# A block of mamba, mixture of experts and attention on eight cores: fillers and PSUM norms at the second attention batch, the last expert step split by expert and summed by token

## The chip, the cores and the metric

One Trainium2 chip, all eight cores. Each core works on two of the 16 batches, from its own copy of the weights, and no core waits for another. The time is the device time in microseconds of the slowest core. An execution of the profiler gives the rows below. Engines are named as in the profile: PE is TensorE, DVE VectorE, ACT ScalarE, POOL GpSimd, SP SyncE; PEld is TensorE loading weights, and SPq SyncE issuing a DMA.

## The reference

```
x = x + mamba(layernorm(x))             # x: 16 batches of 256 tokens, 128 wide
x = x + ffn(layernorm(x))               # expert pass 1
x = x + attn(layernorm(x))
x = x + ffn(layernorm(x))               # expert pass 2

attn: Xn = layernorm(X); Q, K, V, G = split(Xn @ W_in.T + b_in)      # 16 heads of 8
      W = (1e-4 + sqrt(max(|q|^2 + |k|^2 - 2 q.k, 0))) ** -2          # 256 x 256 for each head
      W = W / (1e-4 + sum(W)); out = X + (G * (W @ V)) @ W_out.T + b_out
ffn:  scores = sigmoid(x @ gate_w.T); the 8 of 16 experts with the highest scores + bias
      c = 2.826 * scores / sum of the chosen, 0 for the others
      y = sum over e of c[e] * (silu(x @ w_gate[e].T) * (x @ w_up[e].T)) @ w_down[e].T
          + (silu(x @ shared_gate.T) * (x @ shared_up.T)) @ shared_down.T
```

All in float32; the expert and the score products run as sums of fp16 halves (high and low).

## The kernel before

Each engine has one program, written out by hand in the order in which it runs; they meet by semaphores alone. Tokens of a batch are two tiles (`TT = 2`) of 128.

**Passes of the experts.** `j` counts them: 0 and 1 are the first pass of the core's two batches, 2 and 3 the second. Each has `STEPS = 9` steps: step 0 is the shared expert, steps 1 to 8 two experts each. A step `s` on TensorE is `up` (L844, three fp16 matmuls of 256 columns for gate and up of each expert) and, three steps late, `down` (L859, into `y_ps`). Between them ScalarE takes `silu` (L893), VectorE multiplies with the coefficients (`hidden`: `cu` at L945 or L936, then `h` at L948 or L939), ScalarE takes the high half of `h` (`upper_h`, L899) and GpSimd the low half (`lower_h`, L919). `up` of a step waits for `h` of the step two before it. `h` lies in a ring of four.

The coefficients of each token stand across the partitions. `spread_c` (L679, L683) writes them to HBM and loads them back to all partitions, four experts (512 KB) to a load. In passes 1 to 3 steps 1 to `PICKED = 3` do not wait for that: `pick_c` (L740) brings them from `c16` with a 0/1 matrix on TensorE, two matmuls a step. GpSimd makes that matrix during the second mamba batch (`make_pick`, L663, L665). The end of a pass is `read_y` (L910, ScalarE copies y), `transpose_y` (L881), `update` (L954, VectorE) and, for the second pass, one store of 128 KB by SyncE (L689).

**Attention.** `FIRST` and `SECOND` are the two batches. The front of a batch is: norm, `transpose_z` (L1075), `read_zT`, `project` (L1081, float32), `read_qkvg` (L1112), the halves of q and k (`upper`, `lower` L1131, `repeat_upper` L1034 on GpSimd), their squared norms (`sum_squares` L1135, `squared_norms` L1140, L1142, L1145, through the SBUF tile `norms`), `transpose_qk` (L1091), `read_qkT`. Then 16 scores (L1182), 16 distances (L1190 on VectorE, in the first batch L1195 on ScalarE for every fourth), and on ScalarE by four heads a root (L1206), later log (L1210) and power (L1215). Roots and logs use different tables of ScalarE, so there is a load of a table in between. `weigh` (L1228) multiplies the powers with the values. `residual` (L1020 to L1028, GpSimd) adds the residual and the output's bias.

The front of the first batch runs inside steps 3 to 8 of pass 1: GpSimd does the low half of step 3, the residual, the low halves of steps 4 and 5, `repeat_upper`, the low half of 6, 7, 8. TensorE does `down` of step 6 right before `transpose_qk`, `down` of step 7 after the score of head 7 and that of step 8 after head 10. Between the last score of the first batch and `transpose_z(SECOND)` TensorE has nothing to do. `mamba.stay_busy` (L352) issues matmuls whose result nobody reads, the fillers.

## Time and profile before

| what | us |
|---|---|
| median of 3 runs (226.86 to 227.09) | 227.0 |
| profiled execution, its own time | 227.6 |
| its span on the slowest core (core 1) | 225.8 |
| spans of cores 0, 2, 3, 4, 5, 6, 7 | 224.6, 224.2, 223.7, 224.8, 224.7, 224.0, 225.1 |
| busy on core 1: PE, DVE, ACT, POOL | 180.7, 171.0, 160.3, 132.3 |

The span runs from the first to the last instruction of a core; the profiled execution's own time has 1.8 us more around it. Rows of the timeline give the start, the duration, the engine, the line, what is written and read, and in brackets the idle time of the engine just before, with what ended it. All times are on the clock of that one execution, from the start of the core's span.

### The profile page before, as it was taken

The page shows a single profiled execution, that of the slowest core. Times are in us where ns is not written, and L with a number is a line of the kernel's source. Part 1 is how long each engine was busy: PE and PEld are TensorE (multiplying, and loading weights), DVE is VectorE, ACT ScalarE, POOL GpSimd, SP SyncE. Part 2 cuts the span into 40 slices and gives each one's busy share as a digit, 9 for nine tenths or more (in the row PEclk, how much of TensorE's full clock was granted, in tenths as well). Part 3 has the DMA queues.
Part 4 walks back from the last instruction along what each step waited for, and adds up shares of the span by engine and source line. Part 5 has one row for each costly group of instructions (what it writes and reads, how often), then busy time and mean ns, then how long its engine had stood idle before and what let it go on. Part 6 is the DMA issues. An engine that isn't in the chain of part 4 may idle for free.

```text
span 225.8 us, 3555 instructions; the slowest of 8 cores (223.7 to 225.8 us)
## 1 busy us (share of the span) xinstructions
PE 180.7 (80%) x1278; PEld 124.9 (55%) x1278; DVE 171.0 (76%) x309; ACT 160.3 (71%) x251; POOL 132.3 (59%) x165
## 2 busy tenths in 40 slices
PE   6878639777887899999997665689478889889892
PEld 6746413444554469777765222533376468767771
DVE  4679799999999988684878972868652799586560
ACT  2677998898484744655653999999899954655550
POOL 4592999889999985958894307400001035644461
PEclk9999996999999999999999855967889999999997
DMA  5828994820000840007200000000000034004600
GB/s 75 200 79 155 284 274 143 272 97 0 0 3 14 185 176 3 0 3 194 89 0 3 1 0 1 0 3 0 0 0 3 4 93 189 3 0 75 232 0 23
DMA packets 7075, 16.24 MB, mean 72 GB/s; under 512 B 1185, under 2 KB 3090, under 8 KB 7058
## 3 DMA queue, kind: packets, MB, share of 16 engines
q1 hardware_dynamic: 7058, 16.02, 25.9%
q8 instruction: 10, 0.16, 0.3%
q14 instruction: 7, 0.06, 0.1%
HBM read 15.66 MB, written 0.36 MB: 71 GB/s over the span
## 4 chain that ended last, share of the span: by engine, by line
DVE 27%; PE 24%; issue 14%; ACT 14%; DMA 11%; POOL 8%; POOLq 1%; SPq 1%; DVEq 0%
PE pair L844 9%; DVE m_h L591 8%; DVE a_d L1190 5%; DMA m_b_sb<-b_rows 4%; PE bank L859 4%; ACT a_d L1210 3%; ACT a_d L1215 3%; DMA e_c<-mix 3%; DVE m_hc L598 3%; POOL e_h_lo L919 3%; DVE e_cu L945 2%; DMA mw_small<-w_small 2%; PE bank L1182 2%; PE pair L1228 2%; PE pair L1081 2%
## 5 line engine op out<-in xcount | busy, mean ns | idle before, releaser
L919 POOL TENSOR_TENSOR e_h_lo<-e_h,e_h_hi 128x512 f16<-128x512 f32 (+1 forms) x36 | 39.8, 1109 | 38.6 <-ACT e_h_hi L899 38.4
L338 POOL TENSOR_TENSOR m_h<-m_b_sb,m_dx 128x512 f32<-128x512 f32 x30 | 39.4, 1344 | 5.7 <-DMA m_b_sb<-b_rows 4.8
L844 PE MATMUL pair<-e_x_hi,ew_gate_up_hi 128*128 128x256 f16 x136 | 37.2, 274 | 2.2 <-DVE e_h L948 1.0
L844 PE MATMUL pair<-e_x_hi,ew_gate_up_lo 128*128 128x256 f16 x136 | 37.1, 273 | 0.0
L844 PE MATMUL pair<-e_x_lo,ew_gate_up_hi 128*128 128x256 f16 x136 | 37.1, 273 | 0.0
L591 DVE TENSOR_TENSOR_SCAN m_h<-pair,m_h 128x1024 f32<-128x1024 f32 x14 | 31.9, 2280 | 1.2 <-POOL m_h L338 1.2
L416 PE MATMUL bank<-m_hc,const_ident 128*128 128x512 f32 x56 | 28.0, 625 | 0.0
L506 ACT ACTIVATE pair<-m_delta,mw_small 128x255 f32<-128x255 f32 x56 | 23.1, 461 | 5.6 <-DVE m_h L591 5.5
L899 ACT ACTIVATE e_h_hi<-e_h 128x512 f16<-128x512 f32 (+1 forms) x36 | 21.5, 598 | 4.4 <-DVE e_h L948 3.6
L893 ACT ACTIVATE pair<-pair 128x512 f32<-128x512 f32 x23 | 13.4, 581 | 15.5 <-PE pair L844 15.4
L945 DVE TENSOR_TENSOR e_cu<-pair,e_c 128x512 f32<-128x512 f32 x23 | 15.8, 688 | 8.8 <-PE pair L844 6.3
L859 PE MATMUL bank<-e_h_hi,ew_down_hi 128*128 128x256 f16 x68 | 18.9, 277 | 2.3 <-POOL e_h_lo L919 2.2
L598 DVE TENSOR_TENSOR m_hc<-m_h,bank 128x1024 f32<-128x1024 f32 x16 | 19.1, 1197 | 0.1
L859 PE MATMUL bank<-e_h_hi,ew_down_lo 128*128 128x256 f16 x68 | 18.8, 277 | 0.0
L859 PE MATMUL bank<-e_h_lo,ew_down_hi 128*128 128x256 f16 x68 | 18.8, 277 | 0.0
L352 PEld LDWEIGHTS bank<-const_ident 128*128 128x128 f32 x114 | 15.9, 202 | 5.3 <-issue 5.0
L844 PEld LDWEIGHTS pair<-e_x_hi,ew_gate_up_hi 128*128 128x128 f16 x136 | 13.3, 98 | 7.1 <-issue 1.9
L409 PE MATMUL bank<-m_bc,m_pick 96*128 96x256 f16 x32 | 6.3, 279 | 13.1 <-DVE m_hc L598 13.0
L948 DVE TENSOR_TENSOR e_h<-pair,e_cu 128x512 f32<-128x512 f32 x23 | 15.9, 692 | 1.1 <-ACT pair L893 0.3
L352 PE MATMUL bank<-const_ident 128*128 128x128 f32 x114 | 16.4, 285 | 0.0
L1206 ACT ACTIVATE a_d<-a_d 128x2048 f32<-128x2048 f32 x8 | 15.2, 1908 | 1.0 <-DVE a_d L1190 0.9
L1210 ACT ACTIVATE a_d<-a_d,const_near 128x2048 f32<-128x2048 f32 x8 | 15.7, 1991 | 0.0
(248 smaller groups left out, 406.0 us busy)
## 6 DMA issues: line engine op xcount, KB each, us to landing
e_c<-mix SPq DMA_DIRECT2D x13, 512.0 KB, 8.2
m_b_sb<-b_rows SPq DMA_DIRECT2D x7, 512.0 KB, 7.6
ew_raw_gate_up<-w_gate_up SPq DMA_DIRECT2D x4, 512.0 KB, 10.6
ew_raw_down<-w_down SPq DMA_DIRECT2D x2, 384.0 KB, 15.1
ew_raw_down<-w_down SPq DMA_DIRECT2D x1, 320.0 KB, 15.2
own_x<-x SPq DMA_DIRECT2D x2, 128.0 KB, 3.8
mw_in_w<-w_in_w SPq DMA_DIRECT2D x1, 256.0 KB, 4.5
m_b_sb<-b_rows SPq DMA_DIRECT2D x1, 256.0 KB, 7.1
```

Source lines behind the costliest of these rows:

```text
L338: ins = self.nc.gpsimd.tensor_tensor(self.h[:, pair % 4, :, c], self.b_sb[:, 2 * m:2 * m + 2], self.dx[:, b, c:c + 1].to_broadcast([P, 2, ...
L352: self.nc.tensor.matmul(bank[:, 0:P], self.k.ident[:], self.k.ident[:], start=True, stop=True)
L416: ins = self.nc.tensor.matmul(self.y_ps[:], self.k.ident[:], self.hc[:, pair % 2, n].rearrange("p c t -> p (c t)"), start=(m == 0 and n == ...
L506: ins = self.nc.scalar.activation(self.decay_of(pair)[:, at + 1:at + T], self.delta[:, b, c, 1:T], ACT.Exp, scale=self.neg_a[:, c, 2 * m + ...
L591: self.nc.vector.tensor_tensor_scan(flat, self.decay_of(pair)[:], flat, 0.0, ALU.mult, ALU.add).then_inc(self.s["scanned"], 1)
L598: self.nc.vector.tensor_tensor(self.hc[:, pair % 2], self.h[:, pair % 4], c4, ALU.mult).then_inc(self.s["hc_ready"], 1)
L844: ins = self.nc.tensor.matmul(bank[:, k * T:(k + 1) * T], w[:, e, side], x[:, b], start=(i == 0), stop=(i == 2))
L859: ins = self.nc.tensor.matmul(self.y_ps[:, 0:T], w[:, e], h[:, n % self.RING, own], start=(s == 0 and i == 0), stop=last)
L899: self.nc.scalar.activation(self.h_hi[:, n % self.RING, own], self.h[:, n % self.RING, own], ACT.Copy).then_inc(self.s["h_hi_ready"], 1)
L919: self.nc.gpsimd.tensor_tensor(self.h_lo[:, k, own], self.h[:, k, own], self.h_hi[:, k, own], ALU.subtract).then_inc(self.s["h_lo_ready"], 1)
L945: self.nc.vector.tensor_tensor(cu, u, c, ALU.mult).then_inc(self.s["cu_ready"], 1)
L1210: self.nc.scalar.activation(self.heads(b, 4 * g, 4), self.heads(b, 4 * g, 4), ACT.Ln, bias=self.k.near[:, 0:1]).then_inc(self.s["ln_ready" ...
```

## The change

- `PICKED` is 4 in the last pass (3 in the others), so its load of the coefficients of experts 4 to 7 is gone; the pick matrix is made for 8 experts in place of 6.
- Step 8 of the last pass is split: step 8 takes expert 14, a new step 9 expert 15. `y` is closed after step 7, copied unscaled, and brought to tokens by two matmuls with the identity that open sums in two banks (`sum_y_by_token`); the two last experts add to these sums with `h` as the stationary side, so that tokens and not columns come out (`down_by_token`). The last low half is VectorE's (`lower_last_h`). Updates and stores of that batch go by tile.
- The squared norms lie in PSUM, in the last quarter of the bank that held the projection.
- The first batch's residual moves behind the low half of step 8; the high halves of steps 7 and 8 of pass 1 move from ScalarE to GpSimd.
- The root table is loaded ahead of `read_qkT_on_scalar(FIRST)`.
- 16 fillers ahead of `transpose_z(SECOND)`, 12 ahead of `transpose_av(FIRST)`; `weigh` of the first batch after heads 5, 8, 11 in place of 5, 9, 13.

```diff
-    PICKED = 3
+    PICKED = 4
+    LAST = 2 * NB - 1
...
+        self.last_ps = (t_ps, c_banks[1])
...
+    def experts(self, j, s):
+        if s == 0:
+            return [NE]
+        if j == self.LAST and s >= STEPS - 1:
+            return [NE - 1 - STEPS + s]
+        return [2 * s - 2, 2 * s - 1]
...
+    def picked_steps(self, j):
+        return self.PICKED if j == self.LAST else self.PICKED - 1
...
-        for q in range(1 if self.picks(j) else 0, NE // GROUP):
+        for q in range(self.picked_steps(j) // 2 if self.picks(j) else 0, NE // GROUP):
...
+        for own in ([slice(b * TT + tt, b * TT + tt + 1) for tt in range(TT)] if j == self.LAST else [slice(b * TT, (b + 1) * TT)]):
+            y.eng.wait_ge(self.s["final_ready"], y.next(self.s["final_ready"]))
+            y.eng.dma_start(out[:, own], self.x_sb[:, own]).then_inc(self.s["stored"], 16)
...
+    def sum_y_by_token(self, t):
+        t.eng.wait_ge(self.s["yT_ready"], self.LAST + 1)
+        for tt in range(TT):
+            self.nc.tensor.matmul(self.last_ps[tt][:, 0:P], self.yT[:, tt * P:(tt + 1) * P], self.k.ident[:], start=True, stop=False)
+
+    def down_by_token(self, t, s):
+        n = STEPS * self.LAST + s
+        if s < STEPS:
+            t.eng.wait_ge(self.s["h_lo_ready"], n + 1)
+        else:
+            t.eng.wait_ge(self.s["last_lo_ready"], 1)
+        e = self.experts(self.LAST, s)[0]
+        hi, lo = self.ew.hi["down"][:, e], self.ew.lo["down"][:, e]
+        for tt in range(TT):
+            own = slice(tt * P, (tt + 1) * P)
+            h_hi, h_lo = (h[:, n % self.RING, own] for h in (self.h_hi, self.h_lo))
+            for i, (h, w) in enumerate(((h_hi, hi), (h_lo, hi), (h_hi, lo))):
+                ins = self.nc.tensor.matmul(self.last_ps[tt][:, 0:P], h, w, start=False, stop=(s == STEPS and i == 2))
+            if s == STEPS:
+                ins.then_inc(self.s["o_ready"], 1)
...
+    def upper_h_on_pool(self, g, j, s):
+        n = STEPS * j + s
+        own = slice(0, self.width(j, s))
+        g.eng.wait_ge(self.s["h_ready"], n + 1)
+        self.nc.gpsimd.tensor_scalar(self.h_hi[:, n % self.RING, own], self.h[:, n % self.RING, own], 1.0, 1.0, ALU.mult, ALU.mult).then_inc(self.s["h_hi_ready"], 1)
...
+    def lower_last_h(self, v):
+        k = (STEPS * self.LAST + STEPS) % self.RING
+        v.eng.wait_ge(self.s["h_hi_ready"], STEPS * self.LAST + STEPS + 1)
+        self.nc.vector.tensor_tensor(self.h_lo[:, k, 0:T], self.h[:, k, 0:T], self.h_hi[:, k, 0:T], ALU.subtract).then_inc(self.s["last_lo_ready"], 1)
+
+    def update_last(self, v, tt):
+        v.eng.wait_ge(self.s["o_ready"], self.LAST + 1 + tt)
+        own = self.x_sb[:, self.LAST % NB * TT + tt]
+        self.nc.vector.scalar_tensor_tensor(own, self.last_ps[tt][:, 0:P], W_SCALE ** -2, own, ALU.mult, ALU.add).then_inc(self.s["final_ready"], 1)
...
-        self.norms = sb("norms", [P, 2, TT, 2 * NH])
+    def norms(self, b):
+        return self.front_ps[b][1][:, 3 * W:4 * W].rearrange("p (n a h) -> p n a h", n=2, a=TT)
...
         # gpsimd
+                    if j == 1 and s >= STEPS - 2:
+                        experts.upper_h_on_pool(g, j, s)
                     experts.lower_h(g, j, s)
-                    if j == 1 and s == 3:
-                        attention.residual(g, FIRST)
...
+            attention.residual(g, FIRST)
             attention.norm(g, SECOND)
...
         # tensor
+            mamba.stay_busy(t, 16, bank[1])
             attention.transpose_z(t, SECOND)
...
-                if h in (5, 9, 13):
-                    attention.weigh(t, FIRST, (h - 1) // 4)
+                if h in (5, 8, 11):
+                    attention.weigh(t, FIRST, (h - 2) // 3)
+            mamba.stay_busy(t, 12, bank[3])
             attention.transpose_av(t, FIRST)
...
-            experts.tensor_close(t, 2 * NB - 1)
-            experts.transpose_y(t, 2 * NB - 1)
+            experts.up(t, j, STEPS)
+            experts.down(t, j, STEPS - 3)
+            experts.down(t, j, STEPS - 2)
+            experts.sum_y_by_token(t)
+            experts.down_by_token(t, STEPS - 1)
+            experts.down_by_token(t, STEPS)
...
         # scalar
+            nc.scalar.preload_act_table(ACT.Sqrt)
             attention.read_qkT_on_scalar(a, FIRST, 1)
-            nc.scalar.preload_act_table(ACT.Sqrt)
-            experts.upper_h(a, 1, STEPS - 2)
...
-                    if b == FIRST and g == 0:
-                        experts.upper_h(a, 1, STEPS - 1)
...
-            experts.upper_h(a, 2 * NB - 1, STEPS - 1)
-            experts.read_y(a, 2 * NB - 1)
+            experts.silu(a, experts.LAST, STEPS)
+            experts.upper_h(a, experts.LAST, STEPS - 1)
+            experts.upper_h(a, experts.LAST, STEPS)
+            experts.read_y(a, experts.LAST)
...
         # vector
-            experts.update(v, 2 * NB - 1)
+            experts.hidden(v, experts.LAST, STEPS)
+            experts.lower_last_h(v)
+            for tt in range(TT):
+                experts.update_last(v, tt)
```

GpSimd's order around the front of the first batch, before (`a_nrm` and `own_x` are the residual's, `a_qk` the repeats):

```order
L919 TENSOR_TENSOR e_h_lo<-e_h,e_h_hi 128x512 x2
L1020 TENSOR_SCALAR a_nrm<-a_mv 128x2
L1021 TENSOR_TENSOR a_nrm<-a_nrm,const_half 128x2
L1022 TENSOR_TENSOR a_nrm<-a_nrm 128x2
L1023 TENSOR_SCALAR a_nrm<-a_nrm 128x2
L1026 TENSOR_SCALAR own_x<-own_x,a_nrm 128x128 x2
L1028 TENSOR_TENSOR own_x<-own_x,aw_attn_out_b 128x256
L919 TENSOR_TENSOR e_h_lo<-e_h,e_h_hi 128x512 x2
L1034 TENSOR_SCALAR a_qk<-a_qkvg 128x2x16x8 x2
L919 TENSOR_TENSOR e_h_lo<-e_h,e_h_hi 128x512 x3
```

and now, with the lines of the changed kernel (L960 is `lower_h`, L953 `upper_h_on_pool`, L1090 the repeats, L1076 to L1084 the residual):

```order
L960 TENSOR_TENSOR e_h_lo<-e_h,e_h_hi 128x512 x4
L1090 TENSOR_SCALAR a_qk<-a_qkvg 128x2x16x8 x2
L960 TENSOR_TENSOR e_h_lo<-e_h,e_h_hi 128x512
L953 TENSOR_SCALAR e_h_hi<-e_h 128x512
L960 TENSOR_TENSOR e_h_lo<-e_h,e_h_hi 128x512
L953 TENSOR_SCALAR e_h_hi<-e_h 128x512
L960 TENSOR_TENSOR e_h_lo<-e_h,e_h_hi 128x512
L1076 TENSOR_SCALAR a_nrm<-a_mv 128x2
```

The residual has left the place between the low halves of steps 3 and 4, and two high halves have come in ahead of the low halves of steps 7 and 8.

TensorE from the last scores of the first batch to the first weighing, before:

```order
L1182 MATMUL pair<-a_qkT 128x256 x4
L1075 MATMUL pair<-const_ident,a_z 128x128 x2
L1081 MATMUL pair<-aw_qkvg_w,a_zT 128x512 x2
L352 MATMUL pair<-const_ident 128x128 x12
L1091 MATMUL pair<-const_ident,a_qk 128x128 x16
```

and now:

```order
L1238 MATMUL pair<-a_qkT 128x256 x4
L352 MATMUL pair<-const_ident 128x128 x16
L1131 MATMUL pair<-const_ident,a_z 128x128 x2
L1137 MATMUL pair<-aw_qkvg_w,a_zT 128x512 x2
L352 MATMUL pair<-const_ident 128x128 x12
```

The 16 fillers stand where TensorE waited for `a_z`.

TensorE at the very end, before: the last six `down` matmuls (experts 14 and 15) and the transposes of y:

```order
L859 MATMUL bank<-e_h_lo,ew_down_hi 128x256
L859 MATMUL bank<-e_h_hi,ew_down_lo 128x256
L881 MATMUL bank<-const_ident,e_yT 128x128 x2
```

and now, from the last `down` matmul of step 7 on (L882 is `sum_y_by_token`, L897 `down_by_token`, which issues 12):

```order
L870 MATMUL bank<-e_h_hi,ew_down_lo 128x256
L882 MATMUL bank<-const_ident,e_yT 128x128 x2
L897 MATMUL bank<-ew_down_hi,e_h_hi 128x128
L897 MATMUL bank<-ew_down_hi,e_h_lo 128x128
L897 MATMUL bank<-ew_down_lo,e_h_hi 128x128
L897 MATMUL bank<-ew_down_hi,e_h_hi 128x128
```

The copy and the change to tokens now stand ahead of the last two experts' matmuls, not behind them.

## Rows read from the trace of the kernel before

**Rows 1.** Cores: span and mean granted clock.
```profile
core 1: 225.8 us, clock 0.934
...
core 4: 224.8 us, clock 0.927
```

**Rows 2.** Timeline of core 1, GpSimd, front of the first attention batch.
```profile
113.19 0.19 POOL L1020 TENSOR_SCALAR a_nrm<-a_mv 128x2 f32<-128x2 f32 x1
...
115.75 0.73 POOL L1028 TENSOR_TENSOR own_x<-own_x,aw_attn_out_b 128x256 f32<-128x256 f32 x1
...
118.68 1.12 POOL L1034 TENSOR_SCALAR a_qk<-a_qkvg 128x256 f16<-128x256 f32 x2
119.77 1.15 POOL L919 TENSOR_TENSOR e_h_lo<-e_h,e_h_hi 128x512 f16<-128x512 f32 x1
```

**Rows 3.** The chain that ended last: start, duration, what.
```profile
121.80 0.99 PE bank L1091 x16
```

**Rows 4.** Timeline of core 1, VectorE, the casts of both batches.
```profile
119.88 1.22 DVE L1142 CAST a_qk<-a_norms 128x32 f16<-128x32 f32 x2
...
146.11 0.32 DVE L1142 CAST a_qk<-a_norms 128x32 f16<-128x32 f32 x2
```

**Rows 5.** Timeline of core 1, ScalarE, ahead of the first roots.
```profile
122.81 1.02 ACT L1067 ACTIVATE a_qkT<-bank 128x1024 f16<-128x1024 f16 x1 [3.06 <-PE bank L1091]
123.86 1.28 ACT L1681 ACT_TABLE_LOAD   x1
125.15 0.63 ACT L899 ACTIVATE e_h_hi<-e_h 128x512 f16<-128x512 f32 x1
```

**Rows 6.** Timeline of core 5, second batch's roots (ScalarE) and last distance (VectorE).
```profile
155.01 7.31 ACT L1206 ACTIVATE a_d<-a_d 128x2048 f32<-128x2048 f32 x4
...
159.31 0.68 DVE L1190 TENSOR_SCALAR a_d<-pair 128x512 f32<-128x512 f32 x1
```

**Rows 7.** Timeline of core 1, ScalarE, the second batch's last root.
```profile
160.83 1.91 ACT L1206 ACTIVATE a_d<-a_d 128x2048 f32<-128x2048 f32 x1 [0.48 <-DVE a_d L1190]
```

**Rows 8.** Timeline of core 1, TensorE, front of the second attention batch.
```profile
137.49 0.69 PE L1075 MATMUL pair<-const_ident,a_z 128*128 128x128 f32 x2 [4.17 <-DVE a_z L1102]
138.69 3.39 PE L1081 MATMUL pair<-aw_qkvg_w,a_zT 128*128 128x512 f32 x4 [0.52 <-DVE a_zT L1107]
141.91 2.84 PE L352 MATMUL pair<-const_ident 128*128 128x128 f32 x24
```

**Rows 9.** Core 4: busy time by engine, clock, DMA share, GB/s in two stretches.
```profile
139.00:144.00 5.00, 5.00 (x11) 2.93 (x12) 1.84 (x4) 5.00 (x3) 2.02 (x4) 0.50 0.01 2
...
145.00:146.00 1.00, 1.00 (x11) 0.95 (x9) 1.00 (x3) 1.00 (x1) 1.00 (x3) 1.00 0.00 0
```

**Rows 10.** Timeline of core 1, last pass, picked and loaded steps, TensorE and VectorE.
```profile
206.81 0.39 PE L740 MATMUL bank<-e_c,e_pick 48*128 48x256 f16 x2
...
211.02 0.69 DVE L945 TENSOR_TENSOR e_cu<-pair,e_c 128x512 f32<-128x512 f32 x1 [2.32 <-DMA e_c<-mix]
...
212.50 0.28 PE L844 MATMUL pair<-e_x_hi,ew_gate_up_hi 128*128 128x256 f16 x1 [0.68 <-DVE e_h L948]
```

**Rows 11.** Timeline of core 4, VectorE, the same wait for the load.
```profile
208.97 0.69 DVE L945 TENSOR_TENSOR e_cu<-pair,e_c 128x512 f32<-128x512 f32 x1 [0.62 <-DMA e_c<-mix]
```

**Rows 12.** Timeline of core 1, the end: GpSimd, VectorE, SyncE.
```profile
220.11 1.15 POOL L919 TENSOR_TENSOR e_h_lo<-e_h,e_h_hi 128x512 f16<-128x512 f32 x1 [0.47 <-ACT e_h_hi L899]
...
223.09 0.42 DVE L954 TENSOR_TENSOR own_x<-bank,own_x 128x256 f32<-128x256 f32 x1 [3.73 <-PE bank L881]
223.54 0.39 SPq L689 DMA_DIRECT2D out<-own_x  x1
```

**Rows 13.** Timeline of core 1, GpSimd, second mamba batch: pick matrix, fold of the states.
```profile
68.52 0.73 POOL L663 MEMSET e_pick<- 48x768 f16 x1
69.40 1.86 POOL L665 TENSOR_SCALAR_AFFINE_SELECT e_pick<-e_pick 48x768 f16<-48x768 f16 x2
...
80.27 2.50 POOL L425 TENSOR_TENSOR m_hc<-m_hc 128x512 f32<-128x512 f32 x2 [0.83 <-DVE m_hc L598]
```

More of the change, by code:

```diff
@@ L738, in pick_c @@
             t.eng.wait_ge(self.s["h_ready"], STEPS * j + s - 1)
-        for k, e in enumerate(self.experts(s)):
+        for k, e in enumerate(self.experts(j, s)):
             ins = self.nc.tensor.matmul(self.c_bank(j, s)[:, k * T:(k + 1) * T], self.pick[:, e], self.c16[:], start=True, stop=True)
@@ L852, in down, with last_summed @@
         if j == 0:
-            self.ew.wait_lowered(t, self.ew.piece("down", self.experts(s)[0]))
+            self.ew.wait_lowered(t, self.ew.piece("down", self.experts(j, s)[0]))
         hi, lo = self.ew.hi["down"], self.ew.lo["down"]
-        for k, e in enumerate(self.experts(s)):
+        for k, e in enumerate(self.experts(j, s)):
             own = slice(k * T, (k + 1) * T)
             for i, (w, h) in enumerate(((hi, self.h_hi), (hi, self.h_lo), (lo, self.h_hi))):
-                last = e == NE - 1 and i == 2
+                last = i == 2 and k == len(self.experts(j, s)) - 1 and s == self.last_summed(j)
                 ins = self.nc.tensor.matmul(self.y_ps[:, 0:T], w[:, e], h[:, n % self.RING, own], start=(s == 0 and i == 0), stop=last)
-        if s == STEPS - 1:
+        if s == self.last_summed(j):
             ins.then_inc(self.s["y_ready"], 1)
+    def last_summed(self, j):
+        return STEPS - 2 if j == self.LAST else STEPS - 1
+    def sum_y_by_token(self, t):
[17 more added lines that the diff above has]
+                ins.then_inc(self.s["o_ready"], 1)
     def tensor_step(self, t, j, s):
@@ L870, in down_late @@
             self.down(t, n // STEPS, n % STEPS)
-    def tensor_close(self, t, j):
-        for s in range(STEPS - self.LAG, STEPS):
-            self.down(t, j, s)
     def transpose_y(self, t, j):
@@ L889, in silu @@
         a.eng.wait_ge(self.s["g_ready"], n + 1)
-        bank, side = self.g_ps[n % 2][:, 0:self.width(s)], self.shared_side[:] if s == 0 else self.side[:]
+        bank, side = self.g_ps[n % 2][:, 0:self.width(j, s)], self.shared_side[:] if s == 0 else self.side[:]
         if self.picked(j, s) and s > 1:
@@ L896, in upper_h @@
         n = STEPS * j + s
-        own = slice(0, self.width(s))
+        own = slice(0, self.width(j, s))
         a.eng.wait_ge(self.s["h_ready"], n + 1)
@@ L932, in hidden @@
             return
-        cu = self.cu[:, n % 2]
+        cu = self.cu[:, n % 2, own]
         if self.picked(j, s):
@@ L1343, in _ @@
                 experts.store(y, out_tiles, j)
-            y.eng.wait_ge(experts.s["stored"], y.next(experts.s["stored"], 16 * NB))
+            y.eng.wait_ge(experts.s["stored"], y.next(experts.s["stored"], 16 * (NB - 1 + TT)))
         @block.gpsimd
```

35 lines of the change are left out of this document (17 added, 18 removed).

## The prediction

> **What bounds the kernel now.** I read the cores first. The time is that of the slowest core: 225.8 us of span on core 1, 224.8 on core 4 [rows 1]; the table above has the others. The cores differ by what two waits cost them, so the sum is made for core 1 and for core 4, and the later one decides. The profiled execution took 227.6 us; the 1.8 us outside its slowest span are taken as fixed. The median of the runs is 227.0, so the profiled execution lies 0.6 above it.
>
> The chain of waits shows three stretches that this change touches.
>
> *Front of the first attention batch.* The chain runs over GpSimd here: a residual block that starts at 113.19 and ends with the row at 115.75, then low halves, the repeated upper halves at 118.68, and the low half of step 6 at 119.77 [rows 2]; TensorE consumes that one just before its 16 transposes at 121.80 [rows 3]. VectorE arrives at the same moment from another side: its two small casts took 1.22 us for 2x32 elements, where the same two casts took 0.32 in the second batch with GpSimd idle [rows 4]. So both arms end within 0.2 us of each other and both must be shortened. ScalarE is idle for 3.06 us before it reads the transposes, then loads the root table for 1.28, then splits step 7's h for 0.63 [rows 5].
>
> *Second attention batch.* From the first root to the last power ScalarE has next to no gap. On core 5 four roots run in 7.31 us without a wait, and the last distance, which ends at 159.99, is 0.4 ahead of the root that needs it [rows 6]; on core 1 the last root waited 0.48 for VectorE [rows 7]. So ScalarE and VectorE are balanced within half a microsecond, and only what moves both moves the end. VectorE's side hangs on TensorE: idle for 4.17 us before the second batch's transposes, then a projection at half clock that takes 3.39, then 12 fillers (24 passes) in 2.84 [rows 8]. On core 4 the granted clock stayed at 0.50 (1.2 GHz) from 139 to 144 while TensorE was busy throughout, and rose to 1.00 (2.4 GHz) after that [rows 9]; on core 1 it had risen by the fillers, some 3 us after the projection began.
>
> *The last expert batch.* Step 4 waits 2.32 us for the spread coefficients on core 1 [rows 10]. TensorE had work for most of that; it stood still for 0.68 before the next `up`, 0.85 with the gap that each such wait has. On core 4 VectorE waited 0.62 at that place [rows 11], where later steps wait 0.55 for TensorE anyway: there the load costs nothing. After it TensorE sets the pace, and the last pair goes one behind the other: its low half on GpSimd takes 1.15 and ends at 221.26; six matmuls, the copy of y and two transposes take 1.83 until the update at 223.09, which takes 0.42; the store is issued at 223.54 [rows 12].
>
> **The change, part by part.**
>
> *Norms in PSUM, residual moved, splits 7 and 8 on GpSimd.* Without the residual block GpSimd does the low halves of steps 4 and 5 and the repeats by 117.7 instead of 119.8; the low half of step 6 then waits for ScalarE's split of step 6, which the change does not move, and starts at about 118.9 instead of 119.77: 0.9 sooner. VectorE's casts and the scaling before them read PSUM; I take 0.32 for the casts, the second batch's row, so up to 0.9 goes, and 0.2 of the scaling. The bounds are nothing (the casts are as slow as before) and 1.1. The later of the two arms moves by 0.8 to 0.9. All that follows the transposes moves with them: reads, first distances, hidden step 7.
> What the row shows is a cast that is four times slower while GpSimd works. The Trainium skill (SBUF — State Buffer, Who interferes with whom) has an exclusive shared port pair, which a cast with SBUF operands takes and one with a PSUM input does not; by that rule the casts do return to 0.3. It also says that a VectorE instruction with two SBUF inputs contends with a GpSimd read, so the subtraction ahead of the casts would stay slow; the sum goes without a gain there.
>
> *Root table sooner.* 1.28 us goes into 3.06 of idle time [rows 5]. With step 7's split gone too, ScalarE is ready about 1.9 sooner for the first root, but that root needs three distances of VectorE, which gain only 0.8. So this part gives nothing of its own; ScalarE's stage moves by 0.9 (the 0.8, and 0.1 of waits for y).
> The splits on GpSimd: no row has this shape. From the repeats, 2x256 elements in 1.12 [rows 2], I take 1.1 for 512; bounds 0.6 (ScalarE's) and 1.5. Split and low half together then take 2.3 after h, where ScalarE's way took 2.4 for step 8 because a root stood in front of it. The last `down` of batch 1 comes 0.9 sooner. The residual block, 3.3 us, moves behind it to about 129.1 to 132.4, ahead of the statistics that GpSimd needs at 134.3, so it is covered; without that cover all of it would fall on the norm.
>
> *Fillers.* 16 fillers stand before the second batch's transposes. A filler is two passes of 0.118, so 3.8 us at full clock [rows 8] and 7.6 at half. They start at about 132.4; their input would otherwise be awaited till 136.5. If the clock rises 3.6 us in, they end near 137.8: 1.3 late. But transposes and projection, 0.69 and 3.39 now, then take about 2.2 in place of 4.1, and the projected rows arrive at 141.4 instead of 142.8: 1.4 sooner. Bounds: rise at once, 1.9 sooner; rise after 5.8 us, 0.4 sooner. VectorE needs 0.9 to keep ScalarE's gain on core 4 and 1.4 on core 1. So the front is worth **-0.9 on core 4, -1.4 on core 1**. The 12 fillers ahead of the av transposes lie in idle time of TensorE (nothing, or up to 2 us late at half clock, on a branch with over 1 us to spare); the weighing at heads 5, 8, 11 finds its powers ready, at nothing.
>
> *Fourth picked step.* Two more matmuls on TensorE, 0.39 [rows 10], with its gap 0.43: **+0.43 on both**, as TensorE sets the pace there. Against it stands one load less: **-0.85 on core 1**, 0 on core 4. The next load is wanted 2 us later. The pick matrix grows by a third: memset 0.73 and two selects 1.86 become 0.8 longer; GpSimd had 0.83 idle before it folds the states [rows 13]. Covered, by a hair; bound +0.2.
>
> *Last step split.* In core 1's old times: first expert's `up` ends at 217.1, the other's at 218.4; step 7's low half ends at 219.25 (0.4 sooner, as only 256 columns of silu stand ahead of its split), and the same 1.83 leads from there over y's six matmuls and its copy to the end of the two matmuls that bring y to its tokens: 221.1. Experts 14 and 15 add 12 matmuls of 128 columns. I take 0.066 each, from 16 transposes in 0.99 [rows 3]: tokens 0 done at 221.7, tokens 1 at 221.9. Updates of 0.27, two stores whose issue takes 0.39 each [rows 12]: the second is issued at about 222.6 instead of 223.54. **-1.0**. Bounds: 12 matmuls of 0.118, as a filler's pass, -0.4; -1.3 if the half-size store also lands sooner.
>
> Sum: core 1 -1.4 -0.85 +0.43 -1.0 = -2.8, to 223.0. Core 4 -0.9 +0.43 -1.0 = -1.5, to 223.3. The slowest span goes from 225.8 to 223.3, the profiled execution from 227.6 to 225.1. The median execution is 0.6 faster than that one, most likely by a shorter wait for the load, which now counts for nothing: its gain is 1.9 to 2.5. I take **224.9**.
>
> **Rivals.**
> - *Fillers too late (slower).* The place is TensorE between the first batch's last score and the second batch's transposes. Half clock to the end makes them 7.6 us: 3.5 late, transposes and projection at half clock behind them, rows 2.6 later than now. Core 4 is balanced, so it pays 2.6, gives back 0.6 at the end: about 229.0. It decides from a rise later than 6 us after the first filler. For it: matmuls had already run from 128 to 133 without a rise. Against: the longest unbroken stretch at half clock was about 5 us [rows 9], and the fillers leave no gap. 7%.
> - *Front gains nothing.* The contended casts stay long, or step 6's split gates everything. Then core 4 keeps its 0.6, core 1 loses 1.4: 226.2. 12%.
> - *Tail gains nothing.* The by-token matmuls wait for the copy, then for h's low half on VectorE, and the stores queue; the pick's 0.43 is paid: 225.9. 12%.
> - *Both in full on the core that sets the median.* If that is core 1, 2.8 to 3.2 go: 224.0. 12%.
>
> **How the numbers follow.** Forecast 54%, rivals 7, 12, 12 and 12%, 3% for anything else. About 0.2% (0.45 us) is what a measurement of this kernel can tell from no change. The range from 223.8 to 226.5 takes in the forecast with its bounds, the larger gain and both partial ones; it leaves out the slower side and some of the tails. Slower by more than 0.2%: the filler rival and small surprises, 8%. Within: 5%. Faster: 87%.
>
> **What would show it.** Right: the casts near 0.3 in the first batch; its transposes 0.8 sooner; first-batch roots 0.9 sooner on all cores; the second projection near 1.9 us; no wait of VectorE for a load in the last batch; updates of 0.27 and two stores 0.4 apart. Wrong: a projection still at 3.4 behind the fillers, roots that wait for VectorE by more than 0.5, or a fold of the states that waits for GpSimd.

## The result and the profile after

The changed kernel takes 226.5 us (median of 20 runs, 225.56 to 226.86 but for one); the kernel before took 227.2 beside it. The ratio is 0.9964 (95% interval 0.9954 to 0.9974): 0.7 to 0.8 us faster, where 2.1 were forecast. The time fell just outside the stated range, 223.8 to 226.5. Two of the 20 runs, and one of e8 below, fell in a slower state of the chip in which the cores of one die took longer; ratios and means leave them out.

The cores tell more than the slowest of them. Here are three of the changed kernel's cores: span and mean granted clock.

```profile
core 5: 222.1 us, clock 0.954
...
core 6: 222.5 us, clock 0.954
core 7: 224.9 us, clock 0.939
```

The mean over all cores of 18 runs is 223.3, against 224.5 for the kernel before (23 runs): 1.2 less. But the cores lie further apart (standard deviation 0.93 for 0.53): 27% of them still end at 224.2 or later (77% before), in nearly every run one or more, and the slowest counts.

Core 7 is a fair pair to itself: ScalarE began the squares of the first attention batch (`a_square`) at 117.00, and at 117.05 before. It gained what was forecast up to the start of the second batch's roots, and lost it after. First its front, from the timeline of GpSimd, VectorE, TensorE and ScalarE (these rows answer to [rows 2 to 5]).

```profile
117.06 0.78 POOL L1090 TENSOR_SCALAR a_qk<-a_qkvg 128x256 f16<-128x256 f32 x2 [1.00 <-DVE a_qkvg L1168]
119.36 1.16 POOL L960 TENSOR_TENSOR e_h_lo<-e_h,e_h_hi 128x512 f16<-128x512 f32 x1 [1.52 <-ACT e_h_hi L933]
...
118.39 0.76 DVE L1187 TENSOR_TENSOR a_qk<-a_qkvg,a_qk 128x256 f16<-128x256 f32 x2
...
119.33 0.44 DVE L1198 CAST a_qk<-bank 128x32 f16<-128x32 f32 x2
...
121.24 1.06 PE L1147 MATMUL bank<-const_ident,a_qk 128*128 128x128 f16 x16
...
117.00 0.63 ACT L1106 ACTIVATE a_square<-a_qkvg 128x512 f32<-128x512 f32 x1 [2.19 <-DVE a_qkvg L1168]
...
119.95 1.28 ACT L1743 ACT_TABLE_LOAD   x1
122.33 1.02 ACT L1123 ACTIVATE a_qkT<-bank 128x1024 f16<-128x1024 f16 x1 [1.10 <-PE bank L1147]
...
125.81 1.91 ACT L1262 ACTIVATE a_d<-a_d 128x2048 f32<-128x2048 f32 x1 [1.26 <-DVE a_d L1246]
```

GpSimd waits 1.52 us for step 6's high half, the casts take 0.44, the table load lies in idle time, and the root waits 1.26 for VectorE. Counted from the squares the first root starts after 8.81 us on all eight cores; before it was 9.73 to 9.75. Each core gained 0.92 to 0.94. Next, core 7's TensorE from the fillers on (they answer to [rows 8]).

```profile
132.64 6.28 PE L352 MATMUL pair<-const_ident 128*128 128x128 f32 x32
138.75 0.38 PE L1131 MATMUL pair<-const_ident,a_z 128*128 128x128 f32 x2
139.65 1.98 PE L1137 MATMUL pair<-aw_qkvg_w,a_zT 128*128 128x512 f32 x4 [0.52 <-DVE a_zT L1163]
141.47 2.84 PE L352 MATMUL pair<-const_ident 128*128 128x128 f32 x24
...
146.77 1.05 PE L1147 MATMUL pair<-const_ident,a_qk 128*128 128x128 f16 x16 [2.46 <-DVE a_qk L1201]
...
151.98 1.96 PE L1284 MATMUL pair<-a_d,a_v 128*32 128x256 f32 x16
```

The clock rose at 138 us (at 135 to 138 on the eight cores; 141 to 145 before), so the projection takes 1.98. A gap ahead of the transposes of q and k was there before too, 2.30 on this core:

```profile
147.80 1.05 PE L1091 MATMUL pair<-const_ident,a_qk 128*128 128x128 f16 x16 [2.30 <-DVE a_qk L1145]
```

What is new stands in the stretches of core 7, after and then before: length, busy time of PE, PEld, DVE, ACT and POOL with their counts, granted clock, DMA share, GB/s.

```profile
138.00:148.00 10.00, 7.02 (x60) 5.50 (x62) 6.48 (x14) 10.00 (x6) 4.32 (x8) 1.00 0.01 2
148.00:158.00 10.00, 9.24 (x84) 3.12 (x80) 7.33 (x13) 9.71 (x6) 0.00 (x0) 0.50 0.00 0
```

```profile
148.00:158.00 10.00, 8.49 (x112) 3.71 (x109) 9.06 (x15) 9.97 (x7) 0.00 (x0) 1.00 0.01 2
```

In ten microseconds of the second batch's scores, the clock was at 2.4 GHz before and is at 1.2 now; VectorE, which makes the distances, is busy 7.33 of them and not 9.06. ScalarE's roots then wait (before, core 7 had the same row as core 5 in [rows 6], four roots in 7.31 without a gap).

```profile
153.93 3.81 ACT L1262 ACTIVATE a_d<-a_d 128x2048 f32<-128x2048 f32 x2
158.86 1.91 ACT L1262 ACTIVATE a_d<-a_d 128x2048 f32<-128x2048 f32 x1 [1.12 <-DVE a_d L1246]
161.47 1.91 ACT L1262 ACTIVATE a_d<-a_d 128x2048 f32<-128x2048 f32 x1 [0.70 <-DVE a_d L1246]
```

So core 7 begins the second roots 1.08 us sooner than before and ends them 1.06 later, at 163.38 for 162.32. On cores 2 and 3 another wait is new, that of the squash of the router's scores for TensorE, after a clock that fell again at 167; on core 2:

```profile
174.72 0.18 ACT L763 ACTIVATE bank<-bank 128x32 f32<-128x32 f32 x1 [0.67 <-PE bank L729]
```

The last pass gave back more than was forecast. The end of core 7 by TensorE, GpSimd and VectorE (they answer to [rows 12]):

```profile
220.87 0.71 PE L882 MATMUL bank<-const_ident,e_yT 128*128 128x128 f32 x4 [0.47 <-ACT e_yT L945]
221.42 0.22 PE L897 MATMUL bank<-ew_down_hi,e_h_hi 128*128 128x128 f16 x1
...
222.04 0.22 PE L897 MATMUL bank<-ew_down_lo,e_h_hi 128*128 128x128 f16 x1
...
218.36 1.78 POOL L960 TENSOR_TENSOR e_h_lo<-e_h,e_h_hi 128x512 f16<-128x512 f32 x2 [0.46 <-ACT e_h_hi L933]
...
222.12 0.49 DVE L973 SCALAR_TENSOR_TENSOR own_x<-bank,own_x 128x128 f32<-128x128 f32 x2 [1.52 <-PE bank L897]
```

The twelve matmuls by token start 0.056 us apart (0.62 from first to last), the two updates take 0.49 together, and no core waits for a load in steps 4 to 8. From the load of that pass's silu table to the end of the last update a core takes 42.94 to 43.21 us, where it took 43.63 to 43.68, and 44.48 and 44.26 on cores 1 and 7 with their waits for the load. The pick matrix just fits (it answers to [rows 13]): GpSimd's idle time ahead of the fold of the states went from 0.83 to 0.16 and is still ended by VectorE.

```profile
68.96 0.94 POOL L673 MEMSET e_pick<- 48x1024 f16 x1
70.05 2.32 POOL L675 TENSOR_SCALAR_AFFINE_SELECT e_pick<-e_pick 48x1024 f16<-48x1024 f16 x2
...
80.73 2.50 POOL L425 TENSOR_TENSOR m_hc<-m_hc 128x512 f32<-128x512 f32 x2 [0.16 <-DVE m_hc L598]
```

### The profile page after: what moved, and what is told of

It reads as the page before. It is cut to its first block, busy times and chain, and to the rows that moved or that the text cites. A ratio compares the mean times of both kernels' runs of the same rounds, so it can differ in the third digit from the quotient of the medians.

```text
span 224.9 us, 3695 instructions; the slowest of 8 cores (222.1 to 224.9 us)
## 1 busy us (share of the span) xinstructions
PE 189.8 (84%) x1344; PEld 135.2 (60%) x1344; DVE 170.0 (76%) x313; ACT 159.7 (71%) x251; POOL 133.6 (59%) x167
## 4 chain that ended last, share of the span: by engine, by line
PE 40%; DVE 26%; issue 12%; ACT 12%; DMA 5%; POOL 3%; SPq 0%; DVEq 0%; POOLq 0%
PE pair L855 13%; DVE m_h L591 9%; PE bank L870 6%; DMA m_b_sb<-b_rows 4%; ACT a_d L1266 3%; ACT a_d L1271 3%; PE pair L1284 3%; PE pair L352 3%; DVE m_hc L598 3%; DVE a_d L1246 2%; PE bank L1238 2%; DVE e_cu L998 2%; PE bank L347 2%; DVE e_h L1001 1%; PE bank L751 1%
## 5 line engine op out<-in xcount | busy, mean ns | idle before, releaser
L960 POOL TENSOR_TENSOR e_h_lo<-e_h,e_h_hi 128x512 f16<-128x512 f32 (+1 forms) x36 | 39.3, 1095 | 33.9 <-ACT e_h_hi L933 33.4
L927 ACT ACTIVATE pair<-pair 128x512 f32<-128x512 f32 (+1 forms) x23 | 13.0, 563 | 14.9 <-PE pair L855 14.7
L933 ACT ACTIVATE e_h_hi<-e_h 128x512 f16<-128x512 f32 (+1 forms) x35 | 20.5, 586 | 2.8 <-DVE e_h L1001 1.8
L998 DVE TENSOR_TENSOR e_cu<-pair,e_c 128x512 f32<-128x512 f32 (+1 forms) x23 | 15.3, 665 | 7.6 <-PE pair L855 7.4
L352 PEld LDWEIGHTS bank<-const_ident 128*128 128x128 f32 x114 | 16.8, 212 | 5.3 <-issue 5.0
L870 PE MATMUL bank<-e_h_hi,ew_down_hi 128*128 128x256 f16 x66 | 18.3, 277 | 0.1
L870 PE MATMUL bank<-e_h_lo,ew_down_hi 128*128 128x256 f16 x66 | 18.3, 277 | 0.0
L352 PE MATMUL bank<-const_ident 128*128 128x128 f32 x114 | 17.5, 298 | 0.0
L855 PEld LDWEIGHTS pair<-e_x_hi,ew_gate_up_hi 128*128 128x128 f16 x136 | 13.3, 98 | 5.5 <-issue 1.9
L1246 DVE TENSOR_SCALAR a_d<-bank 128x512 f32<-128x512 f32 x20 | 12.8, 683 | 4.9 <-PE pair L1238 3.2
L1001 DVE TENSOR_TENSOR e_h<-pair,e_cu 128x512 f32<-128x512 f32 (+1 forms) x23 | 15.4, 668 | 1.1 <-ACT pair L927 0.3
## 6 DMA issues: line engine op xcount, KB each, us to landing
ew_raw_down<-w_down SPq DMA_DIRECT2D x2, 384.0 KB, 13.8
```

The source lines that it names most:

```text
L352: self.nc.tensor.matmul(bank[:, 0:P], self.k.ident[:], self.k.ident[:], start=True, stop=True)
L855: ins = self.nc.tensor.matmul(bank[:, k * T:(k + 1) * T], w[:, e, side], x[:, b], start=(i == 0), stop=(i == 2))
L870: ins = self.nc.tensor.matmul(self.y_ps[:, 0:T], w[:, e], h[:, n % self.RING, own], start=(s == 0 and i == 0), stop=last)
L933: self.nc.scalar.activation(self.h_hi[:, n % self.RING, own], self.h[:, n % self.RING, own], ACT.Copy).then_inc(self.s["h_hi_ready"], 1)
L960: self.nc.gpsimd.tensor_tensor(self.h_lo[:, k, own], self.h[:, k, own], self.h_hi[:, k, own], ALU.subtract).then_inc(self.s["h_lo_ready"], 1)
L998: self.nc.vector.tensor_tensor(cu, u, c, ALU.mult).then_inc(self.s["cu_ready"], 1)
```

## The experiments

All ratios are to the kernel before, run on the same chip. This table has one row for each kernel; "q,k to last distance" runs from the second batch's transposes of q and k to the end of its last distance, read on the eight cores of the profiled execution, and "squash late" is the number of those cores on which the squash waited for TensorE.

| kernel | ratio (95%) | mean core | q,k to last distance | squash late |
|---|---|---|---|---|
| before | 1 | 224.5 | 12.1 (4 cores) to 13.7 | 0 |
| the change | 0.9964 (0.9954-0.9974) | 223.3 | 13.3 to 14.7 | 2 |
| e1, no 16 fillers | 0.9975 (0.9964-0.9985) | 223.3 | 12.1 (5) to 13.8 | 5 |
| e2, none of the 28 | 0.9951 (0.9929-0.9972) | 222.7 | 12.1 (6), 13.8, 14.7 | 0 |
| e3, tail alone | 0.9951 (0.9939-0.9963) | 223.6 | 12.1 (3) to 13.0 | 0 |
| e4, 22 in the gap | 0.9915 (0.9902-0.9927) | 222.8 | 12.1 (8) | 5 |
| e5, weighing as before | 0.9983 (0.9974-0.9992) | 223.8 | 13.8 to 14.9 | 1 |
| e6, norms in SBUF | 0.9971 (0.9961-0.9982) | 223.4 | 13.5 to 14.7 | 0 |
| e7, 22 in the gap and 12 later | 0.9888 (0.9874-0.9903) | 222.4 | 12.1 (8) | 0 |
| e8, no fillers, weighing as before | 0.9931 (0.9915-0.9948) | 222.8 | 12.1 (1) to 13.7 | 0 |
| e9, e7 with the old residual | 0.9928 (0.9916-0.994) | 223.2 | 12.1 (8) | 0 |
| e10, e7 with norms in SBUF | 0.9892 (0.9879-0.9904) | 222.3 | 12.1 (8) | 0 |
| e11, e7 with three picked | 0.9894 (0.988-0.9908) | 222.0 | 12.1 (8) | 0 |
| e12, e7 without the 16 | 0.9948 (0.9929-0.9968) | 222.9 | 12.1 (5) to 12.9 | 0 |

**e1 and e2: without fillers.**

```diff
-            mamba.stay_busy(t, 16, bank[1])
...
-            mamba.stay_busy(t, 12, bank[3])
```

e1 drops the first line, e2 both.

> The changed kernel without the 16 fillers ahead of the second batch's transposes. Theory (the fillers bring the rise of the clock forward from 141-144 to 135-137, and with it the next fall from after the second batch's scores into them; one of eight cores then lies at 1.2 GHz through most of the scores, and the slowest core counts): the rise comes at 140-143 again, second projection 3.4 to 3.8 us, the four roots of the second batch take 7.3 to 8.2 us on all cores and not 9.45 on any, the slowest core about 223.4, ratio to before 0.990 to 0.993, faster than the change's 0.9964. Rival (the fillers are worth their 1.4 us and the other parts gave less than forecast): the second projection is late again, roots wait for VectorE on all cores, ratio 0.998 to 1.002.

> The changed kernel without the 16 fillers and without the 12 ahead of the transposes of the weighted values. Theory: as the kernel without the 16 alone, within 0.2% of it, since the 12 lie in idle time; only the fall of the clock at 160 to 170 may move. Rival (the 12 fillers set when the clock falls before the router's transposes at 171): squash at 173.5 waits for TensorE on fewer or more cores than 2 of 8, and the time differs from that kernel's by 0.3% or more.

The theory of e1 fell in part. The rise is at 141 to 144 again and five of eight cores go from q and k to the last distance in 12.1, but the kernel is not faster: 0.9975, between the two expected ranges. A late core is still there in nearly every run, the slowest span being 224.6 to 224.9 in 9 of 11; in the profiled one it is core 5, whose clock fell at 148. In e2 the two kinds of run stand apart: 224.4 to 224.7 in three of twelve, with no core over 222.9, 226.3 to 226.6 in eight, with one or two cores at 224.6 to 224.8, and one run between. Its core 3 in the profiled execution, ScalarE's second roots and a stretch of windows:

```profile
158.74 1.91 ACT L1262 ACTIVATE a_d<-a_d 128x2048 f32<-128x2048 f32 x1 [1.12 <-DVE a_d L1246]
161.34 1.91 ACT L1262 ACTIVATE a_d<-a_d 128x2048 f32<-128x2048 f32 x1 [0.68 <-DVE a_d L1246]
```

```profile
148.00:158.00 10.00, 9.23 (x84) 2.99 (x80) 7.31 (x12) 9.59 (x6) 0.00 (x0) 0.50 0.00 0
```

The same loss as core 7's of the change, with neither of the two new sets of fillers. So they don't bring the late core; the 16 bring a low clock that delays the distances to all eight cores in place of two (e2) or three (e1). On the cores whose clock stayed up there the roots need no new filler, as core 0 of e2 shows:

```profile
116.09 0.63 ACT L1106 ACTIVATE a_square<-a_qkvg 128x512 f32<-128x512 f32 x1 [2.19 <-DVE a_qkvg L1168]
...
153.01 7.31 ACT L1262 ACTIVATE a_d<-a_d 128x2048 f32<-128x2048 f32 x4
```

From the squares to the end of these roots that is 44.23 us, the best of any kernel here (44.23 to 44.26 on every core of e7 below, which has both sets and more).

The rival of e2 was right in its mechanism: the 12 fillers, put down at nothing, move the next fall from 157-162 to 166-169, onto the router's matmuls. Five squashes wait for 0.6 to 0.8 in e1 (core 7 below), none in e2; the mean core is 0.55 lower without them.

```profile
174.55 0.18 ACT L763 ACTIVATE bank<-bank 128x32 f32<-128x32 f32 x1 [0.84 <-PE bank L729]
```

In time the two differ by 0.24%, less than the 0.3% asked for, and their intervals overlap.

**e3: the last pass alone.** The expert functions of the change in the kernel before; front, fillers and weighing untouched.

> The kernel before with the changes of the last expert pass alone (four picked steps, last step split and summed by token); front, norms, residual, root table, fillers and weighing as before. Theory: from the silu table of the last pass on each core gains 0.75 (42.45 in place of 43.2, and 44.05 and 43.83 where the load was waited for), slowest core 225.0 or less, ratio 0.994 to 0.9965. Rival (the tail's gain is in the median core only, as the load's wait moves to step 5): VectorE waits for e_c in the last pass by over 0.3 us, ratio 0.998 to 1.000.

As expected, on each core: 42.93 to 42.96 from the load of the silu table to the end of the last update, no load waited for. (The expectation counts to the start of the updates; as two updates of 0.49 in all stand where one of 0.42 stood, the gain to their end is 0.70 and not 0.75.) This part alone gives at least as much as the whole change.

**e4: the gap filled.**

```diff
             attention.project(t, SECOND)
-            mamba.stay_busy(t, 12, bank[1])
+            mamba.stay_busy(t, 22, bank[1])
             attention.transpose_qk(t, SECOND)
```

> The changed kernel with 22 fillers in place of 12 between the second projection and the transposes of q and k, so that TensorE's idle 2.46 us there are filled to about 0.1. Theory A (the idle stretch is what lets the clock fall at 145 to 148): the clock stays at 2.4 GHz through the second batch's scores on most cores, the second roots take 7.3 to 7.6 on all, slowest core 222.5 to 223, ratio 0.987 to 0.990. Theory B (the clock falls about 10 us after its rise whatever TensorE does): it falls at 145 to 148 as in the change, and 0.0 to 0.3% of difference to the change's 0.9964, or slower by what the fillers end late. Theory C (lateness of the 16 fillers, 0.9 to 2.0 us, is all that was lost): no difference to the change.

The mechanism of theory A held, on all eight cores; the time, 0.9915 with a slowest core of 223.3, lies short of what it expected. TensorE and ScalarE of its slowest core, core 6, and one of its windows:

```profile
140.56 5.07 PE L352 MATMUL pair<-const_ident 128*128 128x128 f32 x44
145.88 1.05 PE L1147 MATMUL pair<-const_ident,a_qk 128*128 128x128 f16 x16 [0.24 <-DVE a_qk L1201]
...
149.97 1.09 PE L1284 MATMUL pair<-a_d,a_v 128*32 128x256 f32 x16
...
153.60 7.32 ACT L1262 ACTIVATE a_d<-a_d 128x2048 f32<-128x2048 f32 x4
```

```profile
148.00:158.00 10.00, 8.63 (x98) 4.48 (x92) 9.69 (x17) 9.97 (x7) 0.00 (x0) 1.00 0.01 2
```

With the idle time ahead of the transposes down from 2.46 to 0.24 the clock stays at 2.4 GHz from 135-138 to 165-168; a weighing takes 1.09 for 1.96, and the roots run without a gap. The 16 fillers end as late here as in the change (137.0 to 138.7; there 136.8 to 138.9), so theory C is out. The next fall, at 165 to 168, now comes just ahead of the router's matmuls, and five squashes wait, up to 0.7.

**e5: the weighing as before**, after heads 5, 9, 13.

> The changed kernel with the first batch's powers weighed after heads 5, 9, 13 as before, in place of 5, 8, 11. Theory (at 1.2 GHz one weighing takes 1.96 us and three scores stand behind it, so on a core whose clock is low from 148 on TensorE sets the pace of the distances; the closer spacing is what makes such a core lose 2 us where the kernel before lost 0.9): no core over 224.2, second roots 8.3 us at most where the clock falls at 148, ratio 0.992 to 0.994. Rival (the low clock costs the same wherever the weighings stand): still one of 8 cores near 224.7 in most runs, ratio 0.996 to 0.997.

The theory fell, with the opposite sign: the mean core is 0.4 later than in the change. What brings the 0.4 is open. The profiled execution does not show the closer weighing to help a core whose clock is low: with the clock at 1.2 GHz for 10.2 us between 145 and 162, core 1 here takes 45.45 from the squares to the end of the second roots, and six such cores of e6 take 45.7 to 46.0.

**e6: norms in SBUF.**

> The changed kernel with the squared norms in SBUF as before. Theory (the casts are slowed by GpSimd's work on SBUF, so PSUM gave 0.8 of them): the two casts of the first batch take 1.0 to 1.2 us again, the scaling 0.39, the first root comes 0.7 to 0.9 later counted from the squares on ScalarE (8.8 now, 9.6 then), mean of the cores 0.7 later. Rival (moving the residual alone freed both arms): the casts fall into GpSimd's idle time, 0.3 to 0.5, and the first root moves by under 0.2.

Half of each: the theory's casts and the rival's root. The casts are slow again, beside GpSimd's low half that starts at 118.72 on this core (4):

```profile
117.75 0.76 DVE L1188 TENSOR_TENSOR a_qk<-a_qkvg,a_qk 128x256 f16<-128x256 f32 x2
...
118.65 1.32 DVE L1199 CAST a_qk<-a_norms 128x32 f16<-128x32 f32 x2
```

but the first root stays at 8.81 after the squares. The subtraction ahead of the casts takes 0.76, where it took 1.60 on this core before, and that had already freed VectorE's arm.

**e7: filled later too.**

```diff
             attention.project_out(t, FIRST)
+            mamba.stay_busy(t, 12, experts.y_ps)
             attention.weigh(t, SECOND, 0)
```

> The changed kernel with 22 fillers in the gap ahead of the transposes of q and k, as in the last kernel of the call before (ratio 0.9915), and 12 more between the output projection of the first batch and its neighbour, the first weighing of the second batch, where TensorE idles 3.26 us. Theory (an idle stretch of over 2 us is followed by a fall of the clock; this one by that at 165 to 168, which made squash of the second expert pass wait 0.2 to 0.8 on some cores): the clock stays up from 137 to the end, no wait of squash, mean of the cores 0.1 to 0.4 less, ratio 0.989 to 0.991. Rival (12 fillers take 2.8 us at full clock and end late on a core whose clock had fallen): ratio 0.992 to 0.995.

As expected, but for one core. Seven of the eight clocks stay up from 135-138 to 221 and later (that of core 3 falls once more, at 169), no squash waits, and the slowest core has 222.7 us. TensorE and ScalarE of core 1:

```profile
164.47 2.84 PE L352 MATMUL bank<-const_ident 128*128 128x128 f32 x24
168.37 1.09 PE L1284 MATMUL bank<-a_d,a_v 128*32 128x256 f32 x16 [1.05 <-ACT a_d L1271]
...
173.72 0.18 ACT L763 ACTIVATE bank<-bank 128x32 f32<-128x32 f32 x1
```

With 224.5 us this is, beside e10 and e11, which can't be told from it, the fastest version tried: 1.1% under the kernel before and 0.8% under the change (ratio of the two ratios 0.992).

**e8: neither filler nor closer weighing.**

> The changed kernel without its 28 fillers and with the weighings after heads 5, 9, 13: norms in PSUM, residual, splits, root table and the whole tail stay. Theory (the weighing's place and not the fillers turns a low clock into a late core): as the kernel without fillers in its good runs, slowest core 222.6 to 223.4, ratio 0.989 to 0.992. Rival (a front 0.9 us sooner alone puts a fall of the clock into the scores of one core in 8, whatever stands between them): two groups of runs, 224.5 and 226.4 us, ratio 0.995.

Between the two. In the five runs that count no core passes 224.1, but four of them have one at 223.8 or more; in the profiled execution that is core 7, whose clock lay low from 148 to 155. Against e2, which has the closer weighing, the mean core is the same to 0.1, so the 0.4 of e5 does not come back here.

**e9 to e12: single parts, on e7,** where each core's time from the first root to its end is the same to 0.13 us (96.90 to 97.03), so that a part's price can be read at once. e9 puts the first batch's residual back between the low halves of steps 3 and 4, e10 the norms into SBUF, e11 has three picked steps in the last pass, e12 lacks the 16 fillers.

> The kernel with the 22 and the 12 later fillers (ratio 0.9888; its clock stays up through both stretches, so the parts can be read singly) with the residual of the first batch back between the low halves of steps 3 and 4. Theory (GpSimd's residual is what held the first root, its 3.3 us end behind the repeats; TensorE takes the low half of step 6 last): the first root comes 0.8 to 1.0 later from the squares (9.6 to 9.8 for 8.81) and every core ends that much later, ratio 0.992 to 0.994. Rival (VectorE's casts were what held it, and they are in PSUM here): first root later by 0.2 at most, ratio 0.989 to 0.990.

The first root comes 9.66 to 9.68 after the squares for 8.81, and the slowest core ends 0.9 later: 0.9928 for 0.9888. On its core 1 (squares at 116.88) the repeats start at 119.02 again, behind the residual and the low halves, and VectorE's subtraction beside them takes 1.59 again, while the casts, from PSUM, stay short:

```profile
116.08 0.73 POOL L1084 TENSOR_TENSOR own_x<-own_x,aw_attn_out_b 128x256 f32<-128x256 f32 x1
...
119.02 1.11 POOL L1090 TENSOR_SCALAR a_qk<-a_qkvg 128x256 f16<-128x256 f32 x2
...
118.27 1.59 DVE L1187 TENSOR_TENSOR a_qk<-a_qkvg,a_qk 128x256 f16<-128x256 f32 x2
...
120.04 0.45 DVE L1198 CAST a_qk<-bank 128x32 f16<-128x32 f32 x2
```

> The same kernel with the squared norms in SBUF. In the changed kernel the casts then took 1.32 instead of 0.44 us and the first root came at the same 8.81. Theory (the PSUM norms take time off VectorE where GpSimd's low half of step 6 is waited for anyway, and cost 0.15 in the second batch, where the step from the read rows to the transposes took 4.40 for 4.25): first root at 8.8, ratio 0.9880 to 0.9895, no difference. Rival (with the clock up the 0.9 of VectorE counts behind the first root): ratio 0.990 to 0.992.

No difference, as the theory said. In the second batch the step from the read rows to the transposes took 4.41 with the norms in PSUM and 4.26 without. The casts took 1.32 on six cores. On cores 0 and 7 they took 0.33, from SBUF, and the instruction behind them was long instead:

```profile
119.19 0.33 DVE L1199 CAST a_qk<-a_norms 128x32 f16<-128x32 f32 x2
119.55 1.22 DVE L1202 TENSOR_TENSOR a_qk<-a_norms,a_qk 128x32 f16<-128x32 f32 x2
```

> The same kernel with three picked steps in the last pass, so the load for experts 4 to 7 is back. Theory (as forecast: a picked step costs TensorE 0.43, the load is waited for on one core or two by up to 2.3): most cores end 0.3 to 0.45 sooner, but in most runs one of eight waits and ends as late or later than now, ratio 0.988 to 0.991. Rival (the load is late on no core now, as nothing else changed in its favour but chance): ratio 0.987.

The theory held in the main: the pass is 0.40 to 0.44 shorter on seven cores, though six of the eight wait 0.8 to 1.7 for the load; on core 2, with the longest wait, the gain is down to 0.2.

```profile
208.75 0.69 DVE L998 TENSOR_TENSOR e_cu<-pair,e_c 128x512 f32<-128x512 f32 x1 [1.70 <-DMA e_c<-mix]
```

The slowest span is the same in the median, 222.7, and the mean core is 0.3 sooner than e7's, so the fourth picked step costs the mean core more than it gives and leaves the slowest where it was.

> The same kernel without the 16 fillers ahead of the second batch's transposes, with the 22 and the 12 later ones. Theory (the 16 bring the rise from 141-144 to 135-138, and only a clock that is up by the 22 fillers lets them end in time): second projection 3.4 to 3.8 us, the 22 fillers end up to 1 us late where the rise comes after 142, cores near 222.8 to 223.5, ratio 0.990 to 0.993. Rival (a busy TensorE after the projection is all that is needed): ratio 0.988 to 0.989, same as with them.

The rival fell. Three of eight clocks fell at 152 to 153, though TensorE had no gap ahead of the transposes; core 2:

```profile
146.79 1.05 PE L1147 MATMUL pair<-const_ident,a_qk 128*128 128x128 f16 x16
...
152.76 1.96 PE L1284 MATMUL pair<-a_d,a_v 128*32 128x256 f32 x16
```

That made them 0.5 to 0.7 later. The slowest core is 1.2 to 1.9 later than e7's in five of six runs; in the profiled one 1.6 of it was a store of core 2 that ended late, and what it was in the others is not recorded. So the 22 fillers alone hold the clock through the scores on five of eight cores, and with the 16 ahead of them on all eight in each of the five kernels that have both (e4, e7, e9, e10, e11). Why a clock that rose at 142 falls at 152 on one core and not on the next is not settled.

## Why the forecast was wrong, by its own steps

- **Norms, residual, splits: right in size (-0.92 for -0.9), wrong in its parts.** The casts did fall from 1.22 to 0.44, and by e6 that is PSUM's doing: with GpSimd at its low half they take 1.32 from SBUF. The Trainium skill (SBUF — State Buffer, Who interferes with whom) has a cast between SBUF tiles take a port pair that VectorE shares with GpSimd, and one that reads PSUM not; the trace agrees, 1.32 against 0.44. But the subtraction, whose 1.60 the sum left as it was, took 0.76, because the residual's new place left GpSimd idle beside it (1.59 again in e9). That alone freed VectorE's arm. By e9 and e10 0.86 of the gain is the residual's, and the norms' place is worth nothing.
- **Root table: as forecast,** nothing of its own, as far as the trace shows; the root waits 1.26 for VectorE instead. No run has this part alone, nor the splits.
- **16 fillers: right as far as it went.** They ended late (transposes at 138.75 on core 7), the projection took 1.98, and core 7's read rows came 1.2 us sooner for 1.4. The rival "too late" did not come. But these 1.2 us were not needed: on the cores of e1 and e2 whose clock stayed up through the scores, the roots end as soon after the squares as in e7, without these 16.
- **The step that failed is the one after it:** "VectorE needs 0.9 to keep ScalarE's gain on core 4 and 1.4 on core 1", so that the front was counted in full once the rows were read that much sooner. The sum took the clock to be up from then on, and the way from the transposes to the last distance to stay as it was, 12.1 to 13.7. With the rise at 135 to 138 the clock fell again at 145 to 148 on all eight cores, inside the scores, and that way took 13.3 to 14.7. The roots took 7.3 to 7.7 on five cores, but 8.4, 8.4 and 9.5 on the other three; core 7's wait of 1.12 for VectorE is what the forecast itself named as a sign of being wrong. From the squares of the first batch to the end of the second batch's last root a core took 45.3 to 46.2 before; in the change 44.3 to 44.6 on five cores, 45.3 on two and 46.4 on core 7, and 44.24 to 44.26 in e7, where the gap is filled. Core 7 thus lost 2.1 there, ended these roots 1.06 later than before, gained 1.32 in the last pass, and came out 0.3 sooner where the sum had 2.8 and 1.5 for its two cores. The profile of before had the fall at 148 on two cores: core 1 waited 0.48 for its last distance [rows 7], with its clock at 1.2 GHz from 148 to 155, and I read this as a balance of two engines and not as a clock that had fallen.
- **12 fillers "at nothing": failed.** By e1 and e2 they push the next fall onto the router: 0.6 to 0.8 on five cores of e1, 0.6 to 0.7 on two of the change.
- **Weighing at 5, 8, 11 "at nothing":** not settled. With the fillers the mean core is 0.4 sooner for it (e5), without them it is not (e8 against e2).
- **Picked step: right,** 0.42 for 0.43, and the load's wait is gone, which gave 0.84 and 0.62 on cores 1 and 7. By e11 a wait of 1.7 takes only 0.2 of that back, where the sum had 0.85 for 2.32.
- **Last step split: mis-sized.** With the pick it gave 0.70 where 0.57 was the sum (e3, on the cores that had lost nothing to the load); so the split is worth 1.12 and not 1.0. The 12 matmuls start 0.056 apart for 0.066.
- **The core that counts.** The sum was made for two cores as if each kept its luck. The mean core gained 1.2, the slowest of the eight, which is another one from run to run, 0.5 by the medians of the spans (225.2 to 224.7).

With both gaps filled (e7) the time falls by 2.5 us, more than the 2.1 of the forecast.

## What to carry to other kernels

A filler that raises TensorE's clock is half a change: the clock must be followed to the next idle gap and the one after it, and the gap that lets it fall filled as well. Ten more fillers in a gap of 2.46 us turned 0.36% into 0.85%, twelve in the next idle stretch, 3.3 us in the change, made it 1.1%. And the fillers are worth only the falls that they prevent: where the clock stayed up without them, the stage behind was as fast. Last, where the slowest of eight cores counts, read all eight before the sum: a wait that one core has in one run another core can have in the next, and a change that speeds the mean while it spreads the cores shows little of its gain.
